# Attention, gate and eight experts on one core: orders rebuilt, ScalarE's norms, a bank for each mix tile, one product for the logits, last down products by tile

### What does this kernel compute?

```python
# layer 1: x is (4, 256, 256), ctx_1024 is (4, 256, 128); Wq, Wk are (128, 128)
query = einsum('bnc,dc->bnd', ctx, Wq) + bq
key   = einsum('bnc,dc->bnd', ctx, Wk) + bk
energy = einsum('bnd,bmd->bnm', query, key)
attention = softmax(energy, axis=-1)
x = x + einsum('bln,bmn->blm', layernorm(x), attention)
# layer 2: xt is layernorm(x) as (1024, 256); Wup is (8, 128, 256), Wdown (8, 256, 128)
logits = tanh(xt @ Wg1.T) @ Wg2.T
top_logits, top_idx = top_k(logits, 2)
scores = zeros_like(logits).at[rows, top_idx].set(softmax(top_logits, axis=1))
h = silu(einsum('td,ehd->teh', xt, Wup) + bup)
down = einsum('teh,eoh->teo', h, Wdown) + bdown
x = x + einsum('te,teo->to', scores, down)
```

### What does the change do?

- Each of the four engines gets a new order of calls. `up(8)` to `up(15)`, the products of the second half, move forward between the first half's down products.
- The second norm's application moves from VectorE to ScalarE (`activation` with scale and bias), and GpSimd computes the bias from the mean. GpSimd also takes the addition of the epsilon.
- Three of the eight low parts of the weights move from GpSimd to VectorE; all three use the subtraction that GpSimd used. `query(0)` moves from ScalarE to VectorE.
- Each mix tile of 128 rows has a bank of its own (`bank_sum`), and VectorE's addition waits for its tile, no longer for the pair.
- The tanh of the gate is laid out in four groups of partitions, with zeros between, and `wg2_t` is block-wise, so that four logits products become one.
- The first loads (query/key weights, first context) go in two halves, and the first product works on half of the context.
- 20 fillers at the start (24 before), and 6 fillers ahead of the first `turn_norm`.
- The last two down products go tile by tile (`down_by_tile`). Two of the last four stores are issued by ScalarE's queue.

```diff
-        bank_qk = [bank_up, [bank_g, bank_nT], bank_up, bank_up]
+        bank_sum = [[bank_mix, bank_g], [bank_up[1], bank_up[0]], [bank_mix, bank_dn[0]], [bank_dn[1], bank_pT]]
+        bank_qk = [bank_up, [bank_g, bank_nT], [bank_mix, bank_up[0]], [bank_up[1], bank_nT]]
...
-            sp.dma_start(wqk_in[:, :], wqk).then_inc(d_wqk, 16)
+            for j in range(2):
+                sp.dma_start(wqk_in[:, j * C:(j + 1) * C], wqk[:, j * C:(j + 1) * C]).then_inc(d_wqk[j], 16)
...
-                    sp.dma_start(wg2_t[:, :], wg2).then_inc(d_wg2, 16)
+                    sp.wait_ge(wg2_zero, 1)
+                    for t in range(TT):
+                        sp.dma_start(wg2_t[t * Q:t * Q + E, t * E:(t + 1) * E], wg2).then_inc(d_wg2, 16)
...
-            for t in range(TT, 2 * TT):
+            for t in (TT, TT + 2):
...
-            def rstd_2(b):
+            def rstd_2n(b):
                 t = tiles(b)
-                pool.wait_ge(var2_ready, b + 1)
+                pool.wait_ge(mv2_ready, (b + 1) * BT)
+                pool.tensor_scalar(ve2[:, t], mv2[:, t, 1], 1.0, EPS, ALU.mult, ALU.add).then_inc(ve2_ready, 1)
+                pool.tensor_scalar(nm2[:, t], mv2[:, t, 0], -1.0, 0.0, ALU.mult, ALU.add).then_inc(nm2_ready, 1)
+                pool.wait_ge(ve2_ready, b + 1)
                 pool.tensor_tensor(rstd2[:, t], ve2[:, t], minus_half[:, t], ALU.pow).then_inc(rstd2_ready, 1)
+            def shift_2(b):
+                t = tiles(b)
+                pool.wait_ge(nm2_ready, b + 1)
+                pool.wait_ge(rstd2_ready, b + 1)
+                pool.tensor_tensor(shift2[:, t], nm2[:, t], rstd2[:, t], ALU.mult).then_inc(shift2_ready, 1)
...
-                pool.wait_ge(var1_ready, b + 1)
+                pool.wait_ge(stat1_step, 2 * (b + 1) * BT)
+                pool.tensor_scalar(ve1[:, t], mv1[:, t, 1], 1.0, EPS, ALU.mult, ALU.add).then_inc(ve1_ready, 1)
                 pool.tensor_scalar(nm1[:, t], mv1[:, t, 0], -1.0, 0.0, ALU.mult, ALU.add).then_inc(nm1_ready, 1)
+                pool.wait_ge(ve1_ready, b + 1)
                 pool.tensor_tensor(rstd1[:, t], ve1[:, t], minus_half[:, t], ALU.pow).then_inc(rstd1_ready, 1)
...
+            def normalise(b, i):
+                sc.wait_ge(shift2_ready, b + 1)
+                t = b * BT + i
+                nc.scalar.activation(norm[:, t, :], res[:, t, :], ACT.Identity, bias=shift2[:, t:t + 1],
+                                     scale=rstd2[:, t:t + 1]).then_inc(norm_ready[b], 1)
...
-                n = slice(b % HB * S, (b % HB + 1) * S)
-                nc.scalar.activation(gate_t[:, n], bank_g[0:E, n], ACT.Tanh).then_inc(gate_t_ready, 1)
+                for i in range(BT):
+                    t = b % HB * BT + i
+                    nc.scalar.activation(gate_t[t * Q:t * Q + E, :], bank_g[0:E, t * P:(t + 1) * P], ACT.Tanh).then_inc(gate_t_ready, 1)
...
-                sc.dma_start(ctx_in[:, 0:S], ctx_t[:, 0:S]).then_inc(d_ctx[0], 16)
+                sc.dma_start(ctx_in[:, 0:P], ctx_t[:, 0:P]).then_inc(d_ctx_first, 16)
+                sc.dma_start(ctx_in[:, P:S], ctx_t[:, P:S]).then_inc(d_ctx[0], 16)
...
+            for t in (TT + 1, TT + 3):
+                sc.wait_ge(out_ready, t - TT + 3)
+                sc.dma_start(out[t * P:(t + 1) * P, :], res[:, t, :]).then_inc(d_out, 16)
...
-                if b == 0:
-                    pe.wait_ge(d_wqk, 16)
-                pe.wait_ge(d_ctx[b], 16)
                 for j in range(2):
-                    if b >= 2:
-                        pe.wait_ge(qk_ready[2 * (b - 2)][j], 1)
+                    if b == 0:
+                        pe.wait_ge(d_wqk[j], 16)
+                    if (b, j) == (2, 1):
+                        pe.wait_ge(qk_ready[0][0], 1)
+                    if (b, j) == (3, 0):
+                        pe.wait_ge(qk_ready[0][1], 1)
+                    if (b, j) == (3, 1):
+                        pe.wait_ge(qk_ready[1][1], 1)
+                    if (b, j) == (0, 0):
+                        pe.wait_ge(d_ctx_first, 16)
+                        nc.tensor.matmul(bank_qk[0][0][:, 0:P], wqk_in[:, 0:C], ctx_in[:, 0:P], start=True, stop=True)
+                        pe.wait_ge(d_ctx[0], 16)
+                        nc.tensor.matmul(bank_qk[0][0][:, P:S], wqk_in[:, 0:C], ctx_in[:, P:S],
+                                         start=True, stop=True).then_inc(qk_done, 1)
+                        continue
...
-            def mix(b):
-                pe.wait_ge(d_xt[b], 16)
-                pe.wait_ge(prob_t_ready[b], 1)
-                if b >= 1:
-                    pe.wait_ge(sum_ready, BT * b)
-                for i in range(BT):
-                    for j in range(BT):
-                        mm = nc.tensor.matmul(bank_mix[:, i * D:(i + 1) * D], xt_in[:, b, j, i * P:(i + 1) * P],
-                                              prob_t[:, b, j], start=(j == 0), stop=(j == BT - 1))
+            def mix(b, i):
+                if i == 0:
+                    pe.wait_ge(d_xt[b], 16)
+                    pe.wait_ge(prob_t_ready[b], 1)
+                if (b, i) == (0, 0):
+                    pe.wait_ge(qk_ready[2][0], 1)
+                elif (b, i) == (0, 1):
+                    pe.wait_ge(qk_ready[1][0], 1)
+                elif (b, i) == (1, 0):
+                    pe.wait_ge(qk_ready[3][0], 1)
+                elif (b, i) == (1, 1):
+                    pe.wait_ge(qk_ready[2][1], 1)
+                elif (b, i) == (2, 0):
+                    pe.wait_ge(sum_ready, 1)
+                elif (b, i) == (2, 1):
+                    pe.wait_ge(exp_ready, 3 * BT + 1)
+                elif (b, i) == (3, 0):
+                    pe.wait_ge(exp_ready, 3 * BT + 2)
+                for j in range(BT):
+                    mm = nc.tensor.matmul(bank_sum[b][i][:, 0:D], xt_in[:, b, j, i * P:(i + 1) * P],
+                                          prob_t[:, b, j], start=(j == 0), stop=(j == BT - 1))
                 mm.then_inc(mix_done, 1)
+            def keep_warm(n):
+                for _ in range(n):
+                    nc.tensor.matmul(bank_nT[:, 0:P], warm[:, :], warm[:, :], start=True, stop=True)
...
+                if b == 0:
+                    keep_warm(6)
...
-                    pe.wait_ge(d_wg2, 16)
-                for t in range(TT):
-                    mm = nc.tensor.matmul(bank_g[:, t * E:(t + 1) * E], gate_t[:, t * P:(t + 1) * P], wg2_t[:, :],
-                                          start=True, stop=True)
-                mm.then_inc(logit_done, 1)
...
+                elif i == 0:
+                    pe.wait_ge(qk_ready[2][1], 1)
                 else:
-                    pe.wait_ge(qk_ready[B - 1][i], 1)
+                    pe.wait_ge(qk_ready[3][0], 1)
+                if i < 2:
+                    pe.wait_ge(sum_ready, 2 * BT)
...
+            def down_by_tile(i):
+                pe.wait_ge(h_hi_ready, i + 1)
+                for t in range(TT):
+                    product(i, t, 0)
+                    product(i, t, 1)
+                    if t == 0:
+                        pe.wait_ge(h_lo_ready, i + 1)
+                    mm = product(i, t, 2)
+                    if t == TT - 1:
+                        mm.then_inc(down_done, 1)
+                    if t == 0:
+                        pe.wait_ge(h_hi_ready, i + 2)
+                    product(i + 1, t, 0)
+                    product(i + 1, t, 1)
+                    if t == 0:
+                        pe.wait_ge(h_lo_ready, i + 2)
+                    mm = product(i + 1, t, 2)
+                    mm.then_inc(sums_done if t < TT - 1 else down_done, 1)
...
+            def add_mix(b, i):
+                t = b * BT + i
+                dve.wait_ge(mix_done, t + 1)
+                if i == 0:
+                    dve.wait_ge(centred[b], BT)
+                    dve.wait_ge(rstd1_ready, b + 1)
+                nc.vector.scalar_tensor_tensor(out=res[:, t, :], in0=bank_sum[b][i][:, 0:D], scalar=rstd1[:, t:t + 1],
+                                               in1=res[:, t, :], op0=ALU.mult, op1=ALU.add).then_inc(sum_ready, 1)
+            def stats2(b, i):
+                t = b * BT + i
+                dve.wait_ge(sum_ready, t + 1)
+                nc.vector.bn_stats(stat2[:, t, :], res[:, t, :]).then_inc(stat2_step, 1)
...
+            def wup_low(n):
+                e = slice(2 * n, 2 * n + 2)
+                dve.wait_ge(wup_hi_ready, n + 1)
+                nc.vector.tensor_tensor(wup_lo[:, e], wup_in[:, e], wup_hi[:, e].bitcast(F32), ALU.subtract).then_inc(wup_lo_ready[n], 1)
```

More of the change, by code:

```diff
@@ L136, in xattn_ffn_kernel @@
         bank_dn = [bank("bank_dn0"), bank("bank_dn1")]
-        bank_qk = [bank_up, [bank_g, bank_nT], bank_up, bank_up]
+        bank_sum = [[bank_mix, bank_g], [bank_up[1], bank_up[0]], [bank_mix, bank_dn[0]], [bank_dn[1], bank_pT]]
+        bank_qk = [bank_up, [bank_g, bank_nT], [bank_mix, bank_up[0]], [bank_up[1], bank_nT]]
         d_ctx = [sem(f"d_ctx{b}") for b in range(B)]
```

(174 more changed lines are left out.)

196 lines of the change are left out of this document (79 added, 117 removed).

### What does the profiler show before the change?

The page is one execution under the profiler, slowest core; times in us unless marked ns, Lnnn a source line. Parts: engine busy times, 40 slices in busy tenths (PEclk is TensorE's granted clock), DMA queues, the critical chain, the costliest instruction groups (busy, mean ns, idle before and its releaser), DMA issues.

```text
span 88.7 us, 1418 instructions
## 1 busy us (share of the span) xinstructions
PE 77.0 (87%) x464; PEld 64.3 (72%) x464; DVE 59.7 (67%) x150; ACT 43.7 (49%) x87; POOL 23.0 (26%) x45
## 2 busy tenths in 40 slices
PE   5999569978965999979988699999999999999950
PEld 5866446765724778858756699889888999989940
DVE  0018579999999799993236999997539953145660
ACT  2334679869975033387646524145058741346200
POOL 6013199919997857100000000000000000000000
PEclk9999999999999999999999999999999999999999
DMA  1899999700000000000499990001999991000015
GB/s 24 234 252 191 385 404 394 318 4 4 0 7 0 0 0 4 0 0 0 91 199 179 265 193 27 0 0 37 190 205 247 203 242 66 0 0 0 11 61 175
DMA packets 6599, 10.22 MB, mean 115 GB/s; under 512 B 808, under 2 KB 3520, under 8 KB 6592
## 3 DMA queue, kind: packets, MB, share of 16 engines
q1 hardware_dynamic: 6304, 9.99, 42.2%
q10 hardware_dynamic: 288, 0.14, 0.6%
HBM read 4.89 MB, written 1.05 MB: 67 GB/s over the span
## 4 chain that ended last, share of the span: by engine, by line
PE 38%; DVE 36%; DMA 9%; issue 7%; ACT 4%; SPq 1%; POOL 1%; DVEq 0%
PE bank_up L508 12%; DMA score_all<-score_t 5%; DVE norm L910 5%; PE bank_up L520 4%; DVE res L800 4%; PE bank_dn L624 3%; DMA ctx_in<-in_ctx_t 3%; PE bank_mix L624 3%; DVE scaled L871 3%; PE bank_pT L624 3%; PE bank_g L624 3%; PE bank_nT L624 3%; DVE diff L834 3%; DVE h_lo L878 2%; PE bank_mix L553 2%
## 5 line engine op out<-in xcount | busy, mean ns | idle before, releaser
L871 DVE TENSOR_TENSOR scaled<-score_all,act 128x512 f32<-128x512 f32 x16 | 11.0, 691 | 11.2 <-ACT act L382 7.0
L382 ACT ACTIVATE act<-bank_up,cols_in 128x512 f32<-128x512 f32 x16 | 11.0, 688 | 14.0 <-PE bank_up L508 14.0
L390 ACT ACTIVATE h_hi<-scaled 128x512 fp32r<-128x512 f32 x16 | 10.0, 630 | 10.5 <-DVE scaled L871 7.3
L508 PE MATMUL bank_up<-nT_hi,wup_hi 128*128 128x512 f32 x32 | 12.8, 400 | 0.0
L508 PE MATMUL bank_up<-nT_hi,wup_lo 128*128 128x512 f32 x32 | 12.5, 392 | 0.0
L508 PE MATMUL bank_up<-nT_lo,wup_hi 128*128 128x512 f32 x32 | 12.5, 391 | 0.0
L878 DVE TENSOR_TENSOR h_lo<-scaled,h_hi 128x512 fp32r<-128x512 f32 x16 | 10.8, 688 | 2.3 <-ACT h_hi L390 2.2
L553 PE MATMUL bank_mix<-prob_t,xt_in 128*128 128x256 f32 x32 | 8.1, 398 | 1.6 <-DVE res L800 1.4
L624 PE MATMUL bank_dn<-wdn_hi,h_hi 128*128 128x256 f32 x32 | 8.2, 286 | 0.8 <-ACT h_hi L390 0.8
L553 PEld LDWEIGHTS bank_mix<-prob_t,xt_in 128*128 128x128 f32 x32 | 5.8, 191 | 3.5 <-issue 2.8
L624 PE MATMUL bank_dn<-wdn_lo,h_hi 128*128 128x256 f32 x32 | 8.0, 280 | 0.0
(11 more groups left out here) (122 smaller groups left out, 166.1 us busy)
## 6 DMA issues: line engine op xcount, KB each, us to landing
score_all<-score_t SPq DMA_DIRECT2D x16, 256.0 KB, 5.0
res<-in_x_tok SPq DMA_DIRECT2D x4, 256.0 KB, 6.3
xt_in<-in_x_t SPq DMA_DIRECT2D x4, 256.0 KB, 6.5
wup_in<-in_wup SPq DMA_DIRECT2D x2, 512.0 KB, 6.5
wdn_in<-in_wdn SPq DMA_DIRECT2D x2, 512.0 KB, 7.1
out<-res SPq DMA_DIRECT2D x2, 256.0 KB, 4.5
out<-res SPq DMA_DIRECT2D x4, 128.0 KB, 1.8
ctx_in<-in_ctx_t SPq DMA_DIRECT2D x3, 128.0 KB, 3.7
```

What stands on the lines that cost most here:

```text
L382: nc.scalar.activation(act[:, i % HS], bank_up[i % 2][:, :], ACT.Silu, bias=bup[:, i % E:i % E + 1]).then_inc(act_ready, 1)
L390: nc.scalar.activation(h_hi[:, i % NB], scaled[:, i % NB], ACT.Copy).then_inc(h_hi_ready, 1)
L508: mm = nc.tensor.matmul(psum, left[a], right[b], start=first and n == 0, stop=last and n == 2)
L871: nc.vector.tensor_tensor(scaled[:, i % NB], score_all[:, h, e], act[:, i % HS], ALU.mult).then_inc(scaled_ready, 1)
```

### How fast was the old version?

| what | value |
|---|---|
| time, median of 3 | 90.44 us (89.4 to 90.79) |
| the profiled execution: its time / its span | 90.75 us / 88.7 us |
| PE busy (matmuls) | 77.0 us, 87% of the span |
| DVE busy (VectorE) | 59.7 us, 67% |
| ACT busy (ScalarE) | 43.7 us, 49% |
| POOL busy (GpSimd) | 23.0 us, 26% |
| chain that ended last | PE 38%, DVE 36%, DMA 9%, issue 7%, ACT 4% |
| granted TensorE clock, mean | 0.952 |

### What was predicted before the run?

TensorE was taken as the bound, busy 77.0 of 88.7 us. Gains of 5.8 us less 1.1 us of costs made 4.7 us, taken as 4.0 us, giving 86.4 us, range 84.0 to 89.3 us.

### Faster or slower?

New time over old: 0.8695, so faster.

The kernel after the change takes 78.82 us (median of 4, 77.96 to 79.41) beside 90.62 us for the kernel before. The ratio is 0.8695 with a 95% interval of 0.8454 to 0.8936; a later set of runs gave 0.8659 (0.858 to 0.8738). That is about 12 us less, where 4.0 us were forecast. The profiled execution of the kernel after took 77.96 us, the fastest of its four.

What follows compares the result with a forecast made beforehand.

Steps and rivals of the forecast that it cites:

- 2.5 us of these 4.7 us as won: TensorE's waits for mix addition, norm, query/key and probabilities (1.4, 1.3, 1.2, 0.8 us): 2.5 us counted as won.
- GpSimd's longer chain: Cost set against the norm's move to ScalarE: about 0.5 us given back per batch.
- the bank for each mix tile: Attention stage: a bank per mix tile removes TensorE's 1.4 us wait for the addition of the mix.
- The norm on ScalarE: Second norm, 2.63 us for two tiles on VectorE: expected about 0.5 us a tile on ScalarE.
- over half of the down stage's waits: Eight second-half up products as filler cover over half of the down stage's 0.9 and 0.8 us waits: 1.0 us.
- The logits: Gate logits, 1.06 us before, become one product, in two halves: 1.5 us won.
- The tail: Kernel's end: last additions by tile overlap with products, and stores have two queues: 0.8 us won.
- The start: Start of the kernel: the prediction's sum lists no gain for it.
- VectorE's three low parts of the weights: Three low parts of the weights on VectorE: counted as a cost of 0.8 us.
- The rival: Each batch waits on ScalarE: 1.5 us for each of four batches, 92.4 us; chance of over 2% slower 0.06.
- as orders seldom give all that they promise: Final step of the sum: the summed gain of 4.7 us was taken as 4.0 us.

Runs made afterwards that it cites:

- the local parts alone: Kernel before with one logits product, tanh in four groups, halved first loads, 20 fillers, last two down products by tile, two store queues: 93.44 us, ratio 1.0249.

### Why was the prediction wrong?

The direction was right, and so was the idea that the change pays by removing TensorE's idle time. The terms were sized wrongly, and two of them by a wrong reading of what a wait is worth: 86.4 us was forecast with a range of 84.0 to 89.3 us, and the kernel takes 78.8 us against 90.6 us.

**The main cause.** TensorE's idle time is gone. In the trace of the kernel before, TensorE stood in listed waits for 7.1 us between its first product and its last; in that after for 0.5 us. Its matmul share of the span rose from 87% to 95%. The new orders did it with two things at once: an attention stage in which no product waits for VectorE, and the second half's up products as filler while the first half's scores and high and low parts are made. With the up products back behind the down products the kernel took 86.25 us, 7.3 us more; with only the up products moved in the kernel before it gained 2.6 us; with everything but them, 4.9 us; with both, 12.2 us. The granted clock is not the cause: of the kernel before, the runs with a mean of 0.993 or more took 90.36 to 90.77 us, and the eight runs of the kernel after, all at 0.999 or more, took 77.96 to 79.81 us. The parts that touch no order (one logits product, halved loads, last products by tile, queues) made the kernel before 2.3 us slower by themselves, 93.44 us where it took 91.53 us beside them (ratio 1.0249).

**Why the two bring more than their sum.** Measured together, the two parts bring 4.7 us more than the sum of what each brings alone. With the up products behind, the quick attention stage is partly given back: the first up product starts 5.7 us earlier (24.93 against 30.61 us), but from there to the last product it takes 57.1 us instead of 54.8 us, because VectorE has low parts of the weights, the ranking and the scaling in one stretch, busy for 9.32 of 10 us, and TensorE works 5.86 of 10 us there. With the up products in that stretch the listed waits of the second layer are 0.2 us in place of 5.3 us. But part of the 5.3 us, 1.6 us at least, are waits ahead of the second half's logits and turned scores, which that kernel left at the early places that the filler allows. How much of the 4.7 us is due to the quick attention stage and how much to these places was not separated.

**The step that failed first: the waits of the attention stage "2.5 us of these 4.7 us as won".** Of the waits of the stage, 4.87 us, 0.3 us were left, and the stage became 6.5 us shorter (5.7 us by a second profile). Nearly half of the sum was taken away for new costs, GpSimd's longer chain above all, and the 2.5 us do not follow from their parts: 1.4 for the addition, 0.6 for query and key, 1.3 and 0.8 for the norm and the probabilities, less 0.5 for each of four batches, are 2.1 us. GpSimd's chain did not end any wait of TensorE but, through the norm on ScalarE, one of 0.2 us. And I priced the bank for each mix tile by the 1.4 us that TensorE waited for the additions. With the mix coupled in pairs again the kernel took 82.34 us, 3.2 us more, since the additions of the third batch stand late in VectorE's order and TensorE waited 2.65 us for them at once. The norm on ScalarE was right in kind: back on VectorE it cost 1.5 us (80.45 us), with about 1 us of uncertainty. On ScalarE two tiles took 1.09 us, as expected.

**The second: up products as filler for "over half of the down stage's waits", priced at 1.0 us.** I priced the filler by the waits of the old schedule. Alone it brought 2.6 us; in the schedule that the other parts made, taking it away cost 7.3 us, of which at least 1.6 us may belong to logits and scores left early.

**The third: listed waits taken for all the idle time.** Of the 12.6 us between the two profiled spans, 3.0 us (2.0 in the attention stage, 1.0 in the second layer) came out of time that the profile calls busy, though the products are the same but for the logits and the fillers. By the second profile of the kernel after it was 2.1 us. The starts of the products show where a part of it lay. The 192 down products, less their listed waits, took 23.58 us from start to start before and 22.83 us after; the energies, the turned probabilities and the turned norms of the attention stage took 0.4 to 0.5 us less each. The query and key products took 0.6 us less in the profile with 77.96 us and 0.3 us more in the second one; what lies between the two is TensorE's pace in the first 6 us, shown in the last section. The Trainium skill, "Perfetto Trace Analysis", section "Identifying the Most-Contended Engine", says that the matmul busy share is a poor measure of how near TensorE is to its limit, and that the busy share of the weight loads, beside the share of the peak rate, is a better one. The trace agrees in direction: the weight loads (PEld) were busy for 72% of the span of the kernel before, well under its 87% of matmuls, and for 82% after. From the page of the kernel before:

```profile
PE 77.0 (87%) x464; PEld 64.3 (72%) x464; DVE 59.7 (67%) x150; ACT 43.7 (49%) x87; POOL 23.0 (26%) x45
```

**Right, or nearly.** The direction was right, and so was the norm's time on ScalarE. The logits were forecast at 1.5 us and gave 1.7 us. The tail was forecast at 0.8 us and gave 0.6 us. The start was counted as nothing and gave 0.7 us. VectorE's three low parts of the weights, counted as a cost of 0.8 us, ended no listed wait with the up products in place. The rival, that ScalarE becomes the engine on which each batch waits, did not come: it is busy 47.6 us, 63% of the span, and TensorE waits for it twice, 0.5 us in all. The discount of 0.7 us "as orders seldom give all that they promise" was no reading of a row, and it pointed the wrong way.

**What is open.** The norm (1.5 us) and the coupling of the mix tiles (3.2 us) were undone one at a time; how the rest of the attention stage's gain splits among the moved calls was not tried. The kernel before's own order of the second half, with the quick attention stage ahead of it, was not run either, so the 4.7 us by which the two parts bring more than their sum are an upper bound.

### What carries over to other kernels?

- Where TensorE is the limit and has 10% of idle time in many small waits, price a reordering by all of them, not by half of each: work that depends on nothing near it (here the second half's up products) closed gaps behind several engines. Here it was worth 2.6 us in the old schedule and up to 7.3 us in the new one, so judge it together with the stages around it.
- Price a buffer or a bank of its own by the order it allows the other engine, not only by the wait it removes: 1.4 us of waits here, and 3.2 us when the coupling came back in the new order.
- A local saving ahead of an unchanged order can lose: quicker first loads made TensorE wait longer (2.06 for 1.18 us), and the granted clock fell behind it.

### What did the runs show of the hardware?

- The clock costs time where TensorE idles. With the local parts alone TensorE stood idle for 2.06 us ahead of 9.85 us, and with the mix in pairs for 2.65 us ahead of 24.31 us; behind each, the granted clock stood at 0.50 for a while. Six gate products of one batch took 1.28 us at 0.50 and 0.70 us at 1.00:

```profile
27.32 1.28 PE bank_g L557 x6
```

```profile
19.79 0.70 PE bank_g L557 x6
```

  The first line is from the chain of the kernel with the mix in pairs (batch 1), the second from that of the kernel after (batch 0). In the runs of the kernel before with a mean clock of 0.98 the spans were 89.3 to 89.9 us, in those with 0.993 to 1.00 they were 88.3 to 88.7 us. The mean does not always order the times so: with the up products back behind, three runs at 0.98 had spans of 83.8 to 84.2 us and the one at 1.00 had 84.7 us. The kernel after had 0.999 to 1.00 in all of its eight runs, 77.96 to 79.81 us, and the runs of before at 0.993 or more took 90.36 to 90.77 us, so at most about 1 of the 12 us can come from such falls. The Trainium skill, "TensorE: Matmul & The Clock Gate", section "What's actually happening", names two levels, 1.2 and 2.4 GHz, and the runs with a fall agree, with 0.50 and 1.00.
- TensorE's pace at the start is in none of these means. Between 4 and 7 us the windows say 1.00 in both profiles of the kernel after, and yet the same two products took twice as long in one of them. From the chain of the second profile, then of the first:

```profile
5.28 0.85 PE bank_g L579 x2
```

```profile
4.85 0.43 PE bank_g L579 x2
```

  Products of 256 columns started every 0.43 us until 6.3 us in the second profile and every 0.22 us from 4.2 us on in the first. With the up products back behind they kept the slow pace until 7.4 us, and in the kernel before until 5.3 us. This makes most of the 0.8 us by which the attention stages of two executions of one kernel differ. The two paces stand as 2 to 1, as the two levels do, but that the clock sets them is inferred, as no window shows a fall there.
- The profiled run of the kernel before shows a mean of 0.95 in every window behind 5.7 us, which is neither level, and its products were not slower for it. Twelve up products, from the chain of before and then of after:

```profile
77.93 2.77 PE bank_up L508 x12
```

```profile
56.98 2.81 PE bank_up L557 x12
```

- A small instruction of VectorE can last as long as one of GpSimd beside it. The selection of 128x32 took 1.28 us in the kernel after, ending as a subtraction of GpSimd ended, and 0.19 us in the kernel before. In the second profile of the kernel after it took 0.17 us, where it began 0.01 us after the subtraction, and the instruction behind it took 1.17 us, to the subtraction's end. It was not tried apart. The rows of after, then of before:

```profile
28.35 1.29 POOL L300 TENSOR_TENSOR wup_lo<-wup_in,wup_hi 128x512 fp32r<-128x512 f32 x1
28.41 1.28 DVE L955 TENSOR_TENSOR sel<-rank,rank_cut 128x32 f32<-128x32 f32 x1
```

```profile
36.80 0.19 DVE L837 TENSOR_TENSOR sel<-rank,rank_cut 128x32 f32<-128x32 f32 x1
```
